# Linear attention and gated FFN: x1 turned by VectorE, cross attention as block-diagonal matmuls

**Profiler page.** The page is one execution under the profiler, slowest core; times in us unless marked ns, Lnnn a source line. Parts: engine busy times, 40 slices in busy tenths (PEclk is TensorE's granted clock), DMA queues, the critical chain, the costliest instruction groups (busy, mean ns, idle before and its releaser), DMA issues.

```text
span 1579.2 us, 23482 instructions; the slowest of 8 cores (1574.3 to 1579.2 us)
## 1 busy us (share of the span) xinstructions
PE 1551.3 (98%) x9154; PEld 727.2 (46%) x9154; DVE 429.5 (27%) x806; ACT 376.8 (24%) x583; POOL 176.5 (11%) x162
## 2 busy tenths in 40 slices
PE   6899999999999999999999999999999999999998
PEld 2345555545554554444444444444444444444443
DVE  0334444343443432121112112111212112111212
ACT  1122332323233243122112112113112112112111
POOL 3122322321221120010000000000000000001001
PEclk9999999999999999999999999999999999999999
DMA  9968766754321372511011011011002002002001
GB/s 139 173 136 161 148 132 136 155 123 96 95 67 55 94 253 83 192 67 40 1 64 44 1 61 47 1 41 67 1 29 79 0 21 87 1 8 73 0 1 54
DMA packets 39339, 119.49 MB, mean 76 GB/s; under 512 B 3904, under 2 KB 3904, under 8 KB 38208
## 3 DMA queue, kind: packets, MB, share of 16 engines
q1 hardware_dynamic: 28992, 81.55, 15.4%
q0 software_dynamic: 10096, 36.18, 14.4%
q10 hardware_dynamic: 144, 0.26, 0.0%
HBM read 120.59 MB, written 48.23 MB: 107 GB/s over the span
## 4 chain that ended last, share of the span: by engine, by line
PE 96%; DMA 2%; POOL 1%; another core or an unknown queue 0%; issue 0%; DVE 0%; POOLq 0%; ACT 0%; DVEq 0%; ACTq 0%
PE ps L224 21%; PE ps L238 21%; PE ps L359 20%; PE ps L179 13%; PE ps L190 7%; PE ps L310 7%; DMA wv_bf<-wv 2%; PE ps L260 1%; PE ps L274 1%; PE ps L281 1%; PE ps L321 1%; PE ps L330 1%; PE ps L299 1%; PE ps L348 1%; POOL x_fm L674 0%
## 5 line engine op out<-in xcount | busy, mean ns | idle before, releaser
L224 PE MATMUL ps<-x_fm,wgu 128*128 128x512 bf16 x1536 | 362.9, 379 | 0.0
L238 PE MATMUL ps<-x_fm,wgu 128*128 128x512 bf16 x1536 | 362.9, 379 | 0.0
L359 PE MATMUL ps<-wd_bf,h_fm 128*128 128x512 bf16 x1488 | 322.5, 379 | 0.0
L422 DVE TENSOR_TENSOR h_fm<-silu_s,ps 128x512 bf16<-128x512 bf16 x192 | 132.1, 688 | 502.0 <-PE ps L238 466.4
L224 PEld LDWEIGHTS ps<-x_fm,wgu 128*128 128x128 bf16 x1536 | 149.8, 98 | 180.2
L238 PEld LDWEIGHTS ps<-x_fm,wgu 128*128 128x128 bf16 x1536 | 149.7, 98 | 178.9
L578 ACT ACTIVATE silu_s<-ps 128x512 bf16<-128x512 f32 x192 | 114.8, 598 | 478.8 <-PE ps L224 478.6
L359 PEld LDWEIGHTS ps<-wd_bf,h_fm 128*128 128x128 bf16 x1488 | 145.6, 98 | 175.6
L591 ACT ACTIVATE sqs<-h1f 128x1024 bf16<-128x1024 f32 x63 | 66.5, 1055 | 366.4 <-DVE h1f L458 288.5
L670 POOL TENSOR_SCALAR h1f<-h1f,stats 128x1024 f32<-128x1024 f32 x31 | 37.0, 1194 | 908.0 <-DVE stats L511 908.0
L190 PE MATMUL ps<-wv_bf,x_fm 128*128 128x512 bf16 x512 | 120.5, 379 | 2.2 <-DMA wv_bf<-wv 2.2
(11 more groups left out here) (73 smaller groups left out, 692.6 us busy)
## 6 DMA issues: line engine op xcount, KB each, us to landing
xr<-x SPq DMA_DIRECT2D x32, 512.0 KB, 4.0
out<-h1f SPq DMA_DIRECT2D x31, 512.0 KB, 2.6
x1t_scr<-x_tm SPq DMA_DIRECT2D x32, 256.0 KB, 2.3
x1f_scr<-x1f SPq DMA_DIRECT2D x32, 256.0 KB, 3.7
wgu_scr<-wgu POOLq DMA_DIRECT2D x16, 512.0 KB, 8.8
x_fm<-x1f_scr SPq DMA_DIRECT2D x8, 1024.0 KB, 6.0
wgu<-wgu_scr SPq DMA_DIRECT2D x4, 2048.0 KB, 14.2
x_in<-x1t_scr SPq DMA_DIRECT2D x32, 256.0 KB, 2.6
```

The lines of the kernel that those rows point to most:

```text
L224: ins = e.matmul(ps[:, b, :], pairs[hc // 4][:, 0, kc, (hc % 4) * P:(hc % 4 + 1) * P], x1_fm[:, f % 2, :, kc, :], start=(kc == 0), stop=(k ...
L238: ins = e.matmul(ps[:, b, :], pairs[hc // 4][:, 1, kc, (hc % 4) * P:(hc % 4 + 1) * P], x1_fm[:, f % 2, :, kc, :], start=(kc == 0), stop=(k ...
L359: ins = e.matmul(ps[:, b + n2, :], h_fm[:, hc, cc * P:(cc + 1) * P], wd[:, hc, n2 * 512:(n2 + 1) * 512], start=(hc == 0), stop=(hc == H3C ...
L422: e.tensor_tensor(h_fm[:, hc, :], silu_s[:, n % 2, :], ps[:, gu_bank(f, hc) + 1, :], ALU.mult).then_inc(sem["h"], 1)
```

**Timings so far.**

| | before |
|---|---|
| time, median of 3 (lowest to highest) | 1580.68 us (1580.41 to 1609.21) |
| time of the profiled execution, its span on the slowest core | 1580.78 us, 1579.2 us |
| TensorE busy | 1551.3 us (98%) |
| VectorE, ScalarE, GpSimd busy | 429.5, 376.8, 176.5 us |
| granted TensorE clock, lowest and highest core | 0.996, 0.998 |
| chain that ended last | TensorE 96%, DMA 2%, GpSimd 1% |

**Computes.**

```python
def attn(x, Wqkv_w, Wqkv_b, out_w, out_b):        # x: 16 x 2048 x 1024, 16 heads of 64
    qkv = x @ Wqkv_w.T + Wqkv_b
    ...
    k = k * scale
    scores = jnp.einsum('bhld,bhmd->bhlm', q, k)
    y = jnp.einsum('bhlm,bhmd->bhld', scores * causal, v)      # no softmax
    ...
    return y @ out_w.T + out_b

def ffn(x, w_gate, w_up, w_down):                  # weights int32 / 127, hidden 3072
    ...
    h = jax.nn.silu(gate) * up
    return jnp.einsum('bsh,dh->bsd', h, wd)

x = _layernorm(x + attn(x, ...))                   # x1 is this value
x = _layernorm(x + ffn(x, ...))
```

**Change tried.** The transposes of x1 on TensorE go. VectorE transposes x1 in blocks of 32x32 (`turn_x1`), and the rest of the turn is left to the store and to a load in four parts; the features of the gate and up weights are reordered on the host to match. The copy of S is laid out as eight block-diagonal 128x128 matrices, so cross takes eight full matmuls; it now stands ahead of intra, right behind `fill(G, 0)`, and the first half of the next chunk's scores moves behind the state update.

```diff
-    x1_fm = put("x1_fm", [P, 2, 4, DC, P], BF16, base)
+    x1_fm = put("x1_fm", [P, 2, 16, DC, 32], BF16, base)
...
             def attend(G):
                 T, c, g = G // 4, G % 4, G % 16
+                if G > 0:
+                    e.wait_ge(sem["res"], G)
+                if g > 0:
+                    e.wait_ge(sem["Sev"], s_evacs(G))
+                    for pair in range(DC):
+                        e.matmul(ps[:, YO + pair // 4, (pair % 4) * P:(pair % 4 + 1) * P],
+                                 S_sb[:, pair, :], qk[T % 2][:, pair, c * P:(c + 1) * P],
+                                 start=(pair % 4 == 0), stop=False, skip_group_check=True)
                 e.wait_ge(sem["mask"], 2 * G + 2)
                 e.wait_ge(sem["vev"], 8 * T + c + 5)
-                if G > 0:
-                    e.wait_ge(sem["res"], G)
                 for h in range(HEADS):
...
-                if g > 0:
-                    e.wait_ge(sem["Sev"], s_evacs(G))
-                    for h in range(HEADS):
-                        r0, pair = 64 * (h % 2), h // 2
-                        ins = e.matmul(ps[r0:r0 + 64, YO + pair // 4, (pair % 4) * P:(pair % 4 + 1) * P],
-                                       S_sb[r0:r0 + 64, pair * 64:(pair + 1) * 64],
-                                       qk[T % 2][r0:r0 + 64, pair, c * P:(c + 1) * P],
-                                       start=False, stop=True, skip_group_check=True)
...
-            def x1_transposes(G):
...
                 more = G + 1 < CHUNKS
-                if more:
-                    scores(G + 1, 0)
                 fill(G, 0)
                 attend(G)
                 update_state(G)
+                if more:
+                    scores(G + 1, 0)
                 fill(G, 1)
+                fill(G, 2)
                 if more:
                     scores(G + 1, 1)
-                fill(G, 2)
                 if more:
                     k_transposes(G + 1)
                 fill(G, 3)
                 out_projection(G)
                 fill(G, 4)
-                if G > 0:
-                    x1_transposes(G - 1)
                 fill(G, 5)
...
-            def x1_evacuation(G):
-                e.wait_ge(sem["x1T"], G + 1)
+            def turn_x1(G):
+                e.wait_ge(sem["ln"], G + 1)
                 if G > 1:
                     e.wait_ge(sem["fm%d" % (G % 2)], 16 * (G // 2))
-                e.tensor_copy(x1f[:, G % 2, :], tr).then_inc(sem["x1ev"], 1)
+                e.transpose(x1y[:, G % 2, :], x1_tm[:, G % 2, :]).then_inc(sem["x1y"], 1)
...
-                    e.activation(S_sb[:], ps[:, ST, :], AF.Copy).then_inc(sem["Sev"], 1)
+                    for r0 in (0, 64):
+                        e.activation(S_sb[r0:r0 + 64, :, r0:r0 + 64],
+                                     ps[r0:r0 + 64, ST, :].rearrange("p (a d) -> p a d", d=64),
+                                     AF.Copy).then_inc(sem["Sev"], 1)
...
+            e.memset(S_sb[:], 0.0).then_inc(sem["const"], 1)
...
-                e.dma_start(out=x1_fm[:, f % 2, :, :, :].rearrange("p s k t -> p s (k t)"),
-                            in_=x1f_scr[4 * f:4 * f + 4].rearrange("s p n -> p s n"),
-                            ).then_inc(sem["lf%d" % (f % 2)], 16)
+                for j in range(4):
+                    e.dma_start(out=x1_fm[32 * j:32 * j + 32, f % 2, :, :, :].rearrange("p c k a -> p c (k a)"),
+                                in_=x1y_scr[16 * f:16 * f + 16, :, j, :].rearrange("c b n -> b c n"),
+                                ).then_inc(sem["lf%d" % (f % 2)], 16)
...
-    wgu = np.ascontiguousarray(gu.reshape(2, 6, 512, DC, P).transpose(1, 4, 0, 3, 2)).reshape(6, P, 8192)
+    wgu = np.ascontiguousarray(gu.reshape(2, 6, 512, 4, DC, 32).transpose(1, 3, 5, 0, 4, 2)).reshape(6, P, 8192)
```

More of the change, by code:

```diff
@@ L39 @@
     "proj", "kev", "qev", "vev", "kscale", "sc", "mask", "y", "yev", "S", "Sev", "kT", "ktev",
-    "op", "xob", "res", "sq", "mean", "var", "sqrt", "rstd", "ln", "x1T", "x1ev",
+    "op", "xob", "res", "sq", "mean", "var", "sqrt", "rstd", "ln", "x1y",
     "g", "u", "silu", "h", "dn", "last",
@@ L49, in s_evacs @@
 def s_evacs(G):
-    return G - G // 16
+    return 2 * (G - G // 16)
 def gu_bank(f, hc):
@@ L87, in build_core_program @@
     x1t_scr = nc.dram_tensor("x1t_scr", [CHUNKS, P, D], BF16, kind="Internal").ap()
-    x1f_scr = nc.dram_tensor("x1f_scr", [CHUNKS, P, D], BF16, kind="Internal").ap()
+    x1y_scr = nc.dram_tensor("x1y_scr", [CHUNKS * 4, 32, 4, 256], BF16, kind="Internal").ap()
     probe = nc.alloc_sbuf_tensor("_base_probe", [P, 4], F32)
@@ L122, in build_core_program @@
     y_fm, _ = at("y_fm", [P, DC, P], BF16)
-    x1f, _ = at("x1f", [P, 2, D], BF16)
-    S_sb, _ = at("S_sb", [P, 512], BF16)
+    x1y, _ = at("x1y", [P, 2, D], BF16)
+    S_sb, _ = at("S_sb", [P, DC, P], BF16)
     vb_bc, _ = at("vb_bc", [P, D], BF16)
@@ L209, in gate @@
                 if hc == 0:
-                    e.wait_ge(sem["lf%d" % (f % 2)], 16 * (f // 2 + 1))
+                    e.wait_ge(sem["lf%d" % (f % 2)], 64 * (f // 2 + 1))
                 if f == 0 and hc % 4 == 0:
@@ L275, in attend @@
                                    v[T % 2][:, c, h * 64:(h + 1) * 64], at_sb[:, G % 2, at_slot(h), :],
-                                   start=(pair % 4 == 0), stop=(g == 0), skip_group_check=True)
-                if g > 0:
-                    e.wait_ge(sem["Sev"], s_evacs(G))
-                    for h in range(HEADS):
-                        r0, pair = 64 * (h % 2), h // 2
-                        ins = e.matmul(ps[r0:r0 + 64, YO + pair // 4, (pair % 4) * P:(pair % 4 + 1) * P],
-                                       S_sb[r0:r0 + 64, pair * 64:(pair + 1) * 64],
-                                       qk[T % 2][r0:r0 + 64, pair, c * P:(c + 1) * P],
-                                       start=False, stop=True, skip_group_check=True)
+                                   start=(g == 0 and pair % 4 == 0), stop=True, skip_group_check=True)
                 ins.then_inc(sem["y"], 1)
@@ L317, in k_transposes @@
                     e.wait_ge(sem["kev"], 8 * T + 8)
-                if G > 2:
-                    e.wait_ge(sem["x1ev"], G - 2)
+                if G > 0:
+                    e.wait_ge(sem["ktev"], G)
                 for fc in range(DC):
@@ L322, in k_transposes @@
                 ins.then_inc(sem["kT"], 1)
-            def x1_transposes(G):
-                e.wait_ge(sem["ln"], G + 1)
-                e.wait_ge(sem["ktev"], min(G + 3, CHUNKS))
-                if G > 0:
[L328 to L331, removed]
             def down(f, cc):
@@ L342, in down @@
                 else:
-                    e.wait_ge(sem["x1ev"], CHUNKS)
+                    e.wait_ge(sem["ktev"], CHUNKS)
                     e.wait_ge(sem["Sev"], s_evacs(CHUNKS - 1))
@@ L362, in down @@
                 ins.then_inc(sem["dn"], 1)
-            e.wait_ge(sem["const"], 7)
+            e.wait_ge(sem["const"], 8)
             first_projections()
@@ L395, in _ @@
                 up(0, hc)
-                if hc == 13:
-                    x1_transposes(CHUNKS - 1)
             for f in range(TILES):
@@ L534, in _ @@
                 more = G + 1 < CHUNKS
+                fill(G, 0)
                 if more:
                     causal(G + 1, 0)
-                fill(G, 0)
                 fill(G, 1)
+                fill(G, 2)
                 if more:
                     causal(G + 1, 1)
-                fill(G, 2)
                 fill(G, 3)
@@ L546, in _ @@
                 if G > 0:
-                    x1_evacuation(G - 1)
+                    turn_x1(G - 1)
                 fill(G, 5)
@@ L553, in _ @@
                     if f == 0 and hc == 13:
-                        x1_evacuation(CHUNKS - 1)
+                        turn_x1(CHUNKS - 1)
                     if f > 0 and hc == 1:
@@ L612, in _ @@
                 if (G + 1) % 16 > 0:
-                    e.wait_ge(sem["S"], s_evacs(G + 1))
-                    e.activation(S_sb[:], ps[:, ST, :], AF.Copy).then_inc(sem["Sev"], 1)
+                    e.wait_ge(sem["S"], s_evacs(G + 1) // 2)
+                    for r0 in (0, 64):
+                        e.activation(S_sb[r0:r0 + 64, :, r0:r0 + 64],
+                                     ps[r0:r0 + 64, ST, :].rearrange("p (a d) -> p a d", d=64),
+                                     AF.Copy).then_inc(sem["Sev"], 1)
                 fill(G, 2)
@@ L716, in _ @@
                     e.wait_ge(sem["tm%d" % (G % 2)], 16 * (G // 2))
-                    e.wait_ge(sem["x1T"], G - 1)
+                    e.wait_ge(sem["x1y"], G - 1)
                 normalise(G, x1_tm[:, G % 2, :])
@@ L736, in store_x1, with store_x1y @@
                 e.dma_start(out=x1t_scr[G], in_=x1_tm[:, G % 2, :]).then_inc(sem["tm%d" % (G % 2)], 16)
-            def store_x1f(G):
-                e.wait_ge(sem["x1ev"], G + 1)
-                e.dma_start(out=x1f_scr[G], in_=x1f[:, G % 2, :]).then_inc(sem["fm%d" % (G % 2)], 16)
```

(8 more changed lines are left out.)

**Effect.** The kernel after takes 1556.36 us (median of 4 runs, 1555.78 to 1557.94) against 1580.55 us before (median of 4, measured beside it): 24.2 us less. By the 2% mark that counts as no change; it is clear of the noise all the same.

The account below looks back on a forecast made before the run. TensorE was taken to bound the kernel throughout, busy 98% of the span. Savings of 14.4, 3.6 and 3.1 us, 21.1 us in all, taken from 1580.7 us gave 1560 us, range 1553 to 1572.

Parts of the forecast that it names:

- The transposes: Attention chunks on TensorE: removing 32 groups of x1 transposes, 0.45 us each, saves 14.4 us.
- The cheaper cross: Cross term in the attention chunks: eight full matmuls take about 0.45 instead of 0.57 us, 30 times, saving 3.6 us.
- The seams: Dense group followed by half-array matmuls: one of three such places per chunk goes, 31 x 0.10 = 3.1 us saved.
- What was expected not to show: VectorE's turn of x1, the split state copy on ScalarE, the finer reload, a starting memset: none above 1 us.
- The way to the other side: Gate and up: reading x1 in 32-column runs slows 3072 matmuls by a tenth, about 1625 us; slower by over 2%: 0.06.

**Why the prediction was right, and which terms were off.**

The forecast was 1560 us (1553 to 1572), a gain of 1.3%; measured were 1556.36 us and 1.5%. The main cause of the outcome: TensorE runs without idling through the attention chunks, so what leaves its order leaves the time. From the second chunk to the end, where at least four of the eight cores agree to 0.02 us in each kernel, the change saves 23.7 us: 13.6 are the transposes of x1 (1489.33 to 1475.77 us with the turn of x1 alone), and the other 10.2 are nearly all changes of tile shape (the rows and columns of the array that a matmul takes up) between neighbouring groups of matmuls, which fell from eight to five a chunk (1475.77 to 1465.61 us with the rest of the change).

- The transposes: forecast 32 x 0.45 = 14.4 us. With the turn of x1 alone the kernel took 1566.11 us, 13.8 us under the 1579.94 us beside it. Right, but for a wait of 0.6 us that the longer turn on VectorE brings in.
- The cheaper cross: forecast 0.12 us per chunk, 3.6 us, because eight full matmuls would take 0.45 us where the sixteen small ones took 0.57. This step failed. The 0.45 was read off the transposes, which stand between full matmuls, the 0.57 off a group that stands between other shapes, so nearly all of the difference was the change of shape and not the work. With the block-diagonal cross in its old place added to the turn alone the time stayed, 1566.13 against 1566.11 us, and the chunk went from 16.743 to 16.730 us.
- The seams, places where half-array matmuls follow a dense group: forecast one fewer a chunk at 0.10 us, 3.1 us in all. The price was near, the number wrong: only the meeting of a dense group with half-array matmuls was counted, but intra (128x64), cross (64x64), state (128x64) and scores (64x128) are four neighbours of three shapes, and each pair of unlike shapes costs nearly the same: the first matmul of the new shape starts 0.09 to 0.10 us late, the second another 0.01 to 0.025 us.

The count of changes sets the chunk's period in all five kernels with the turn (gathered: the first half of the next scores stands behind the state):

| kernel with x1 turned on VectorE | changes of shape per chunk | period of a chunk, us | from the second intra group to the end, us |
|---|---|---|---|
| cross small, order of before | 8 | 16.743 | 1475.77 |
| cross block-diagonal, order of before | 8 | 16.730 | 1475.17 |
| cross block-diagonal between intra and state, scores gathered | 7 | 16.623 | 1472.52 |
| cross small in front of intra, scores gathered | 6 | 16.515 | 1469.04 |
| cross block-diagonal in front of intra, scores gathered (the change) | 5 | 16.397 | 1465.61 |

From eight to five is 0.346 us, 0.115 us a change; every change less in the table is worth 0.11 to 0.12 us. The block-diagonal form pays only in front of intra, where it has the shape of the dense group before it: there it spares the sixth change, 16.515 to 16.397 us, and with the same matmuls moved behind intra the kernel took 1562.81 us. The two wrong terms together, 6.7 us, fell 3.5 us short of the 10.2 us measured, and the transposes gave 0.8 us less than forecast: 21.1 us were forecast in all, and 23.7 us came. That the total came so close is in part luck: 3.6 us were forecast for work that hardly got cheaper, and they stood in for changes of shape that were not counted. Some chunks have no cross or no state, so the traces show 254 changes in the run in the old order and 165 in the new one: 89 fewer, about 10.2 us at 0.115 us each.

"Changing tiling mode (not just tile) drains the TensorE", says the Trainium skill, TensorEngine Tiling (Array Packing), section Tiling Modes. These traces agree that a change of shape costs TensorE time, about 0.115 us each; that a drain is what takes it they do not show.

- What was expected not to show, by more than 1 us: the turn takes VectorE 1.25 us instead of 0.69. Nothing was to wait for it; one wait of TensorE appears, 0.6 us, once in the run, behind the turn that VectorE does in the last chunk. TensorE waits nowhere in the run for the split copy of the state or for the finer reload.
- The way to the other side, gate and up slowed by runs of 32 columns, to 1625 us: it did not happen. Gate's 1536 matmuls have a mean of 379 ns in both kernels.

**What to carry to other kernels.**

Where TensorE never idles, list the small groups of matmuls with the tile shape of each, and price every change of shape between neighbours; order them so that like shapes meet, and put a group in the dense shape next to the dense work. A group's cost read from a timeline holds the change behind it, so compare two groups only where their neighbours are alike. Here, padding small matmuls with zeros to the full array was worth it for the neighbours it joined, not for the matmuls themselves.

**What the runs showed of the hardware.**

Sixteen half-array matmuls of 128 columns, two at a time, take 0.47 us with a change of shape ahead of them and none behind, eight full ones 0.45 us with neither: half the array's work per matmul, the same pace per pair, 56 ns. A change of tile shape, between any two of 128x128, 128x64, 64x64 and 64x128 that met here, cost 0.10 to 0.12 us of TensorE's time. The 64x64 matmuls of the cross term, which used only two of the four quarters, were no faster than the 128x64 ones of intra (0.57 us each, with a change of shape behind either). VectorE's transpose of 128x1024 bf16 in blocks of 32x32 took 1.25 us.
